# Graph network on one core: the order of gathers and adds in the message stage, and a bias on TensorE in the node update

## The edit

In `messages` the gathers ahead of the first add are those of chunk 0 and of the first two groups (8 columns) of chunk 1; later each add group of a chunk is followed by one group of gathers, the second half of the next chunk behind the first two add groups and the first half of the chunk after that behind the last two. Chunks 0 and 1 send their adds in pairs of columns, with `cross` masks and TensorE sums for these pairs only (7 in place of 19). Chunk 0 matches chunk 1's keys ahead of its own z, as all other chunks do. z is summed in PSUM and read from there by the relu. In `nodes_out` the bias of the first group of each full chunk comes from a matmul of a row of ones with three copies of the bias, and VectorE applies relu and residual of that group in `finish`, so `settle` has seven tiles.

```diff
+    def groups_of(c):
+        return [(j, 2) for j in range(0, EC, 2)] if isinstance(c, int) and c < 2 else tgroups
+
+    def together(c, j, i):
+        return any(j0 <= j < i < j0 + n for j0, n in groups_of(c))
 ...
-            def chunk(c, b, ahead=True):
-                if ahead:
-                    wait_apart(pool, k.pool_past, ready, c + 3)
-                    pick(b, 0)
-                    pick(b, 1)
+            def pick_group(b, g):
+                j0, n = tgroups[g]
+                for j in range(j0, j0 + n):
+                    pick(b, j)
+
+            def chunk(c, b, rows_left=2):
                 wait_apart(pool, k.pool_past, to_done, c + 1)
-                for j, n in tgroups:
+                for j, n in groups_of(c):
                     add_group(c, b, j, n)
-                    if ahead:
-                        for i in range(j + 2, min(j + 2 + n, EC)):
-                            pick(b, i)
-            for b in range(2):
-                wait_apart(pool, k.pool_past, ready, b + 1)
-                for j in range(EC):
-                    pick(b, j)
+                    if (j + n) % TG and j + n < EC:
+                        continue
+                    g = j // TG
+                    if g < NT // 2 and rows_left > 0:
+                        pick_group(1 - b, g + NT // 2)
+                    if g >= NT // 2 and rows_left > 1:
+                        if g == NT // 2:
+                            wait_apart(pool, k.pool_past, ready, c + 3)
+                        pick_group(b, g - NT // 2)
+            wait_apart(pool, k.pool_past, ready, 1)
+            for g in range(NT):
+                pick_group(0, g)
+            wait_apart(pool, k.pool_past, ready, 2)
+            for g in range(NT // 2):
+                pick_group(1, g)
 ...
-            chunk(ECHUNKS - 2, 0, ahead=False)
-            chunk(ECHUNKS - 1, 1, ahead=False)
+            chunk(ECHUNKS - 2, 0, rows_left=1)
+            chunk(ECHUNKS - 1, 1, rows_left=0)
 ...
-                        for a in range(i):
+                        for a in [a for a in range(i) if together(c, j0 + a, j)]:
 ...
-                opening = isinstance(c, int) and c == 0
-                if after and not opening:
+                if after:
                     match(c + 1, 1 - b)
 ...
-                    v.tensor_tensor(z[:, js, 0:D], z[:, js, 0:D], ps_q[g % 2][:, 0:n * D].rearrange("p (j f) -> p j f", j=n),
-                                    op=ALU.add).then_inc(q_kept, 1)
-                    v.wait_ge(q_kept, NT * c + g + 1)
-                    v.scalar_tensor_tensor(out=z[:, js, 0:D], in0=z[:, js, 0:D], scalar=0.0,
+                    zs = ps_q[g % 2][:, 0:n * D].rearrange("p (j f) -> p j f", j=n)
+                    v.tensor_tensor(zs, z[:, js, 0:D], zs, op=ALU.add).then_inc(q_summed, 1)
+                    v.wait_ge(q_summed, NT * c + g + 1)
+                    v.scalar_tensor_tensor(out=z[:, js, 0:D], in0=zs, scalar=0.0,
                                            in1=k.w2[:, :].unsqueeze(1).to_broadcast([P, n, D]), op0=ALU.max,
-                                           op1=ALU.mult).then_inc(step, 1)
-                at(4 + NT)
+                                           op1=ALU.mult).then_inc(q_kept, 1)
+                v.wait_ge(q_kept, NT * (c + 1))
 ...
-                if opening:
-                    match(c + 1, 1 - b)
 ...
-                    if g == 1 and after and not opening:
+                    if g == 1 and after:
                         rows_of_keys(c + 1, 1 - b)
 ...
-                        later = [a for a in range(j + i + 1, EC) if (j + i, a) in pair_at]
+                        later = [a for a in range(j + i + 1, EC) if together(c, j + i, a)]
 ...
-                if opening:
-                    rows_of_keys(c + 1, 1 - b)
 ...
+    def straight(ch, g):
+        return g == 0 and ch.parts == P
 ...
                 v.wait_ge(mul_done, q + 1)
+                if straight(ch, g):
+                    x = x1[ch.buf][:, j:j + n, 0:D]
+                    v.scalar_tensor_tensor(out=x, in0=ps_y[b][:, 0:n * D].rearrange("p (j f) -> p j f", j=n), scalar=0.0,
+                                           in1=x, op0=ALU.max, op1=ALU.add).then_inc(y_done, 1)
+                    return
 ...
-                x = x1[ch.buf][0:ch.parts, 0:ch.tiles, 0:D]
+                js = slice(NGROUP if straight(ch, 0) else 0, ch.tiles)
+                x = x1[ch.buf][0:ch.parts, js, 0:D]
 ...
                 wait_past(pe, y_done, q - 1)
+                if straight(ch, g):
+                    pe.matmul(ps_y[b][:, 0:n * D], k.ones[0:1, :], bias_row[:, :, :].rearrange("p j f -> p (j f)"),
+                              start=True, stop=False)
                 for i in range(n):
                     y = ps_y[b][0:p, i * D:(i + 1) * D]
-                    ins = pe.matmul(y, turned[b][:, i, 0:p], k.wl[:, :], start=True, stop=True)
+                    ins = pe.matmul(y, turned[b][:, i, 0:p], k.wl[:, :], start=not straight(ch, g),
+                                    stop=i == n - 1 or not straight(ch, g))
```

More of the change, by code:

```diff
@@ L1490, in messages @@
         m.sem("me_v_done"), m.sem("me_v_kept"), m.sem("me_out_free"))
-    STEPS = 4 + NT
+    STEPS = 4
+    q_summed = m.sem("me_q_summed")
     halves = pairs.rearrange("n (two f) -> (n two) f", two=2)
@@ L1770, in nodes_out @@
     stored = m.sems("no_stored", NB_OUT)
+    bias_row = m.sb("no_bias_row", [1, NGROUP, D])
+    row_done = m.sem("no_row_done")
     biased, norm_done = m.sem("no_biased"), m.sem("no_norm_done")
@@ L1812, in finish @@
                                 k.bl[0:ch.parts, :].unsqueeze(1).to_broadcast([ch.parts, n, D]), op=ALU.add).then_inc(y_done, 1)
+            for j in range(NGROUP):
+                ins = v.tensor_copy(bias_row[:, j, :], k.bl[0:1, :])
+            ins.then_inc(row_done, 1)
             def settle(ch):
-                x = x1[ch.buf][0:ch.parts, 0:ch.tiles, 0:D]
+                js = slice(NGROUP if straight(ch, 0) else 0, ch.tiles)
+                x = x1[ch.buf][0:ch.parts, js, 0:D]
                 v.wait_ge(y_done, ch.c * NGROUPS + ch.groups())
-                v.scalar_tensor_tensor(out=x, in0=total[ch.buf][0:ch.parts, 0:ch.tiles, 0:D], scalar=0.0, in1=x,
+                v.scalar_tensor_tensor(out=x, in0=total[ch.buf][0:ch.parts, js, 0:D], scalar=0.0, in1=x,
                                        op0=ALU.max, op1=ALU.add).then_inc(res_done, 1)
@@ L1912, in body @@
                     multiply(now, g)
+            pe.wait_ge(row_done, 1)
             node_chunks(pe, body, lead=1, buffers=NB_OUT)
```

## The program it belongs to

```python
def _L1_gnn_ref(x, edge_index, W1, b1, W2, b2, Wl, bl):
    row, col = (edge_index[0], edge_index[1])
    xc = x[row]
    xn = x[col]
    h = jax.nn.relu(xc @ W1[:d] + xn @ W1[d:] + b1)
    mask = jax.nn.sigmoid(h @ W2 + b2)[:, 0]
    seg_sum = jax.ops.segment_sum(mask, row, num_segments=n)
    w = mask / (seg_sum[row] + 1e-09)
    agg = jax.ops.segment_sum(w[:, None] * xn, row, num_segments=n)
    deg = jax.ops.segment_sum(jnp.ones_like(mask), row, num_segments=n)
    out_emb = jnp.where((deg > 0)[:, None], 0.5 * x + 0.5 * agg, x)
    return jax.nn.relu(out_emb @ Wl + bl)

h = jnp.maximum(_layernorm(x, axis=-1), 0.0)
x = x + _L1_gnn_ref(h, edge_index, ...)
```

## Baseline

| quantity | value |
|---|---|
| time, median of 3 runs | 3063.55 us (3062.62 to 3064.24) |
| the profiled execution | 3063.45 us, span 3061.7 us |
| message stage on GpSimd: first gather to end of the last add | 1527.66 to 2811.86 us |
| GpSimd from 2000 to 2400 us: busy, instructions | 323.52 us, 252 |
| VectorE, compares of the first chunk (14 `same`, 19 `cross`) | 1528.78 to 1541.47 us |
| node update: VectorE busy from 2900 to 3000 us | 99.41 us |
| node update: the same stretch, ScalarE and TensorE busy | 88.26 and 68.90 us |
| node update: the same stretch, DMA | 335 GB/s, share 1.08 |

### Its profile

The page is one execution under the profiler, slowest core; times in us unless marked ns, Lnnn a source line. Parts: engine busy times, 40 slices in busy tenths (PEclk is TensorE's granted clock), DMA queues, the critical chain, the costliest instruction groups (busy, mean ns, idle before and its releaser), DMA issues. The chain is left out here.

```text
span 3061.7 us, 37606 instructions
## 1 busy us (share of the span) xinstructions
PE 1356.8 (44%) x8926; PEld 1247.1 (41%) x8926; DVE 2037.6 (67%) x6464; ACT 1194.6 (39%) x2709; POOL 2152.3 (70%) x1973
## 2 busy tenths in 40 slices
PE   5888786222222222222245544444344444432666
PEld 5888786112111221111234443344344334421555
DVE  7877775787787776767656665555645555541999
ACT  5877775334333333333322221212121121212887
POOL 6777776777777777777776888888888888874000
PEclk9989986555655565555566666666667666665999
DMA  8999986434444444444343444444434444434996
GB/s 245 347 323 333 319 305 212 154 134 153 148 133 133 144 145 145 133 132 132 105 84 58 59 64 62 62 63 62 63 59 76 81 81 80 80 40 99 308 333 210
DMA packets 332488, 451.91 MB, mean 148 GB/s; under 512 B 43206, under 2 KB 272128, under 8 KB 327390
## 3 DMA queue, kind: packets, MB, share of 16 engines
q1 hardware_dynamic: 216542, 312.63, 30.3%
q0 software_dynamic: 113088, 137.57, 23.8%
q10 hardware_dynamic: 2752, 0.60, 0.1%
HBM read 209.19 MB, written 261.01 MB: 154 GB/s over the span
## 5 line engine op out<-in xcount | busy, mean ns | idle before, releaser
L1523 POOL DMA_INDIRECT sums<-me_out,me_to x392 | 627.0, 1599 | 151.0 <-issue 120.7
L1115 POOL DMA_INDIRECT node_pairs<-at_out,put_at x392 | 388.2, 990 | 119.4 <-issue 118.8
L1515 POOL DMA_INDIRECT me_prod<-node_pairs,me_at x392 | 383.0, 977 | 125.7 <-issue 118.6
L283 POOL DMA_INDIRECT at_src<-by_src,src_at x392 | 374.7, 956 | 130.6 <-issue 123.8
L706 POOL DMA_INDIRECT dst_rows<-in_x_dram,in_dst_at x392 | 373.5, 953 | 128.3 <-issue 115.5
L1401 PE MATMUL at_ps_t<-ident,at_h 128*128 128x128 f32 x392 | 102.3, 406 | 757.3 <-ACT at_h L1374 664.9
L1401 PEld LDWEIGHTS at_ps_t<-ident,at_h 128*128 128x128 f32 x392 | 72.0, 212 | 773.5 <-ACT at_h L1374 773.2
L1591 DVE SCALAR_TENSOR_TENSOR me_same<-me_ps_r,me_keys,upto 128x128 f32<-128x128 f32 x392 | 115.3, 348 | 340.0 <-PE me_ps_r L1712 330.6
L1747 PE MATMUL me_ps_v<-me_msg,me_same 128*128 128x130 f32 x784 | 168.5, 321 | 202.3 <-DVE me_msg L1664 202.3
L1736 PE MATMUL me_ps_q<-w_dst,me_turned 128*128 128x128 f32 x784 | 141.8, 345 | 196.5 <-DVE me_prod L1651 196.5
L1747 PEld LDWEIGHTS me_ps_v<-me_msg,me_same 128*128 128x128 f32 x784 | 137.8, 231 | 210.3 <-issue 180.1
(11 more groups left out here) (258 smaller groups left out, 4662.6 us busy)
## 6 DMA issues: line engine op xcount, KB each, us to landing
node_pairs<-pair_rows SPq DMA_DIRECT2D x39, 1300.0 KB, 7.8
at_dst<-by_dst SPq DMA_DIRECT2D x28, 924.0 KB, 8.7
by_src<-src_rows SPq DMA_DIRECT2D x39, 660.0 KB
by_dst<-dst_rows SPq DMA_DIRECT2D x39, 660.0 KB, 8.9
sums<-blank SPq DMA_DIRECT2D x28, 910.0 KB
no_total<-sums SPq DMA_DIRECT2D x39, 650.0 KB, 7.3
h_rev<-at_h SPq DMA_DIRECT2D x28, 896.0 KB, 3.7
me_h<-h_rev SPq DMA_DIRECT2D x196, 128.0 KB
```

What stands on the lines that cost most here:

```text
L283: pool.indirect_dma_start(self.rows[b][:, j, :], None, by_src[:, :], bass.IndirectOffsetOnAxis(self.at[b][:, j:j + 1], 0)).then_inc(self.p ...
L1115: pool.indirect_dma_start(pairs[:, :], bass.IndirectOffsetOnAxis(put_at[b][:, j:j + 1], 0), out_rows[b][:, j, :], None, bounds_check=N - 1 ...
L1515: pool.indirect_dma_start(prod[b][:, j, :], None, halves[:, :], bass.IndirectOffsetOnAxis(at_in[b][:, j:j + 1], 0)).then_inc(picked[b], 16)
L1523: pool.indirect_dma_start(sums[:, :], bass.IndirectOffsetOnAxis(at_out[b][:, i:i + 1], 0), out[b][:, i, :], None, compute_op=ALU.add).then ...
```

## Timing with the edit

New time over old: 0.9979, so close to no change.

| kernel | time, median | span of the profiled execution | ratio to before, 95% interval |
|---|---|---|---|
| before | 3063.39 us | 3061.7 us | |
| after | 3056.70 us | 3057.1 us | 0.9979 [0.9971, 0.9986] |

What follows compares the result with a forecast made beforehand. GpSimd was taken to bound the messages and VectorE the node update. The sum was 3063.5 + 13 (messages) + 2 (steady part) - 13 (node update) = 3065 us, no change, range 3051 to 3084 us.

Steps and rivals of the forecast that it cites:

- The change leaves its instructions and only moves its idle time: Message stage: GpSimd issues without pause, 323.52 us of work and 252 gaps of 0.30 us filling 400 us; its instructions stay.
- GpSimd needs 44.6 us for a chunk: Message stage, steady part: GpSimd's time per chunk, against a chunk ready near 44 us after its predecessor's first add.
- a later release of `ps_q`: Message stage, steady part: 0.65 us, counted with about 2 us of landing in when a chunk is ready.
- The order of the message stage: Message stage, opening and end: the messages lose about 13 us, 14 and a half less 1.5.
- one wait of 18 us ahead of the first add: Opening: chunk 1's match delays chunk 0's z by some 12 us; first add at 1573, GpSimd idles 18 us once.
- six landings of pairs without gathers between: Opening: the landing of such a pair's adds is exposed, 2.25 us beyond the gap, six times: 13.5 us.
- 16 us at the end in place of 17.5: Last two chunks: about 7 us wait for chunk 27 and four exposed landings, where eight landings cost 17.5 us before.
- 14.5 us for the opening: Opening: the loss forecast there, against earlier idle of about 4.5 us before the first add and 13 us before chunk 1.
- The steady part: Message stage, middle chunks: ready near 44 us, GpSimd needs 44.6 us; no loss, 2 us allowed.
- The chain from z to the second eviction: Message stage: forecast to take 18.5 us, used for GpSimd's wait of about 7 us for chunk 27.
- The node update: In `nodes_out`, VectorE-bound: settle falls from ten tiles to seven, 0.45 us of a 5.93 us pitch; 13 us gained.
- letting DMA take some back: Node update: DMA, already at 335 GB/s, may reduce the gain of up to 17 us over 39 chunks to 13 us.

## Afterwards

### Why the prediction was wrong

The prediction took GpSimd's own work in the message stage as fixed ("The change leaves its instructions and only moves its idle time") and forecast 15 us lost there, 13 us won in the node update, 3065 us in all, no change. The kernel took 3056.70 us, 6.7 us less than before: the node update is 13.6 us shorter and the message stage only 6.8 us longer. There GpSimd idles 16.4 us more, near the 15 us of the forecast, but its adds are busy for 7.5 us less (7.0 us less with z in PSUM alone) and its gathers for 2.2 us less (as with the new order alone), where the prediction had nothing.

**The step that failed: GpSimd needs 44.6 us for a chunk, whatever the change does.** Summing z in PSUM was priced as a later release of `ps_q` and as nothing else. It shortens GpSimd's instructions. With z summed in PSUM alone, everything else as before, the kernel was 8.1 us faster (ratio 0.9974 [0.9964, 0.9984]), and the adds were busy for 620.0 us in place of 627.0. Before, the relu of z had two tensor operands in SBUF, z and `w2`. From 1690 to 2700 us of that trace, 23 GpSimd DMA instructions (21 adds, 2 gathers) began inside this relu and at least 0.31 us before its end (one that began together with it is left out). Every one was 0.19 to 0.46 us longer than one at the same place in its group (1.62 us for the first add), and the longer, the more of the relu was left. The 20 adds that began inside the z sum, which has one operand in SBUF and one in PSUM, at least 0.38 us before its end, were at most 0.02 us longer. Nor was any of the 46 instructions longer (by more than 0.003 us) that began inside the 3.17 us multiplication that forms `msg`, which also has one operand in SBUF and one in PSUM. With z in PSUM the relu has one operand in SBUF, and no add took more than 1.643 us where the longest had taken 2.082 us. That takes away one long add in nearly every chunk, and GpSimd's chunk fell from 44.7 to 44.4 us.

The Trainium skill says, in "SBUF — State Buffer", section "SBUF: two separate sides", that VectorE and GpSimd share a pair of SBUF ports as an exclusive lock, and that a VectorE operation with two SBUF inputs takes it against a GpSimd operation that reads SBUF. By that rule an add that begins inside the relu of before is held up and one that begins inside the relu of after is not, and the trace agrees (2.082 and 1.643 us at most). The same section of the Trainium skill has the side that comes second blocked whole, for GpSimd and VectorE alike. Here a relu that began 0.23 us into an add (1928.81 us with the order changed alone) still took 0.43 us, its ordinary time for two columns, and no relu before took more than 0.73 us. The measurement decides: here the relu does not pay, only a GpSimd instruction that begins inside it.

**The order of the message stage costs what was forecast.** The prediction had about 13 us more of idle time: one wait of 18 us ahead of the first add, because chunk 1's match now stands ahead of chunk 0's z; six landings of pairs without gathers between, 13.5 us; and 16 us at the end in place of 17.5. (Its 14.5 us for the opening is half a microsecond more than its own terms give, 18 + 13.5 - 17.5.) The trace has 18.4, 15.1 and 16.4 us beyond the gaps. A pair's landing costs 2.2 to 2.8 us, not 2.25. With this order alone the kernel was 12.0 us slower (ratio 1.0040 [1.0025, 1.0056]), and without it the rest of the change gave 3043.09 us, 13.6 us better than the whole. So the order is the reason that 20.9 us of gains show as 6.7.

**The steady part was nearly as tight as forecast.** A chunk was to be ready near 44 us after its predecessor's first add. It is ready at 44.4 us, and GpSimd, now faster, waits about 0.1 us in most chunks, 2.3 us in all; 2 us were allowed. The chain from z to the second eviction was worked out as 18.5 us and 0.65 us, and one of 19.2 us is measured, but that is luck in part. Before, over chunks 2 to 26, the chain took 16.9 to 18.5 us (median 17.7), and the chunk that the prediction read is the longest of them. With the order changed alone the median is 17.9 us, and with z in PSUM too it is 19.2 us, so z in PSUM costs that chain about 1.3 us and not 0.65. The waits are a cost that the parts have only together: with the order alone, or with z in PSUM alone, GpSimd's gap ahead of a chunk's first add in the steady part stays at 0.30 us (0.35 us once). In the times this is not clear of noise: the three parts alone sum to -8.1 - 13.9 + 12.0 = -10.0 us, the whole is -6.7 us, and the interval of each part is 3 us or more to either side.

**The node update was right in place and size, in size partly by luck.** 13 us were forecast; the stage is 13.6 us shorter, and alone it gave 13.9 us (ratio 0.9958 [0.9943, 0.9973]). VectorE's operation for relu and residual falls from 1.49 to 1.09 us, 0.40 us and not 0.45, and the pitch by the same. The first group's own operation did not grow (0.50 us, as the bias addition in that place before), and the added matmul fits into TensorE's idle time: it is busy for 88.37 of 100 us in place of 68.90, and VectorE stays at 99.38. Of 39 x 0.40 = 15.6 us, 1.6 us are lost at the start: from the end of the last add to the first such operation it takes 22.0 us in place of 20.4. The prediction came from 17 to 13 us by letting DMA take some back. That is not shown: its rate rose from 335 to 342 GB/s with the pitch, and VectorE shows no idle time.

### What to carry to other kernels

Where an engine paces a stage by instructions of equal kind, look at the maximum beside the median of their durations: a spread that recurs once in each round is a collision, and the neighbour's instruction under which the long ones begin names it. An operand moved from SBUF to PSUM on VectorE can be worth time on GpSimd and none on VectorE. And a change of several parts should be priced and tried by part: here 20.9 us of gain were bundled with an order of work that costs 13.6 us.

### What the runs showed of the hardware

An indirect DMA instruction of GpSimd that begins inside a VectorE operation with two SBUF operands is longer by what is left of that operation less 0.12 to 0.14 us (2.04 us in place of 1.56 us with 0.62 us left). One that is already under way when such an operation begins is not longer (1.55 us), nor were three that began within 0.04 us of the start of the relu. This is not the relu's alone: with z in PSUM, a gather in the program's first stage that began 0.15 us into a comparison of two SBUF operands, 0.41 us before its end, took 1.23 us in place of 0.95. GpSimd, with nothing else to issue, waits 2.2 to 2.8 us beyond the gap for the accumulating indirect DMA of one column that it issued last.
